# Token loads of the output moved behind the second quarter of the third layer, and fewer idle transposes at the start

## What was changed

The first-half token loads wait for another event: not for the last relu of the second layer, but for the end of the second quarter of the third layer's first half (`p_kg` counts the finished quarters one to three of each half). TensorE has itself waited for all those relus before that quarter. The number of idle transposes behind each of the first four tiles goes from 24 to 10.

```diff
-WARM_LN = 24
+WARM_LN = 10
...
                     for tt in range(4):
                         if half == 0:
-                            e.wait_ge(a_rl, 3 * NSG * (b + 1))
+                            e.wait_ge(p_kg, 6 * b + 2)
                         else:
                             e.wait_ge(s_out[tt], 16 * (2 * b + half))
                         rows = slice(b * 512 + tt * 128, b * 512 + (tt + 1) * 128)
                         e.dma_start(ob[tt][:], dx.ap()[rows, half * 512:half * 512 + 512]).then_inc(s_ob[tt], 16)
```

## The program it belongs to

```python
def reference(x, in_proj_w, out_proj_w, k0, k1, k2, s0, s1, s2):
    xn = _layernorm(x)                      # 8 sequences x 2048 tokens x 1024
    # windowed attention: 16 heads of 64, rotary q and k, a token sees itself and 249 before it
    q, k, v = split(xn @ in_proj_w.T)
    attn = softmax(where(mask, rope(q) @ rope(k).T / 8, -inf))
    s = (attn @ v) @ out_proj_w.T
    # three layers of +1/-1 weights: 2048 -> 4096 -> 4096 -> 1024
    h = s0 * concat([xn, -xn]) @ sign(k0)
    h = s1 * (relu(h) * 2) @ sign(k1)
    h = s2 * (relu(h) * 2) @ sign(k2)
    return x + s * silu(h)
```

## Baseline

| what | value |
|---|---|
| time, median of 3 runs | 1556.61 us (lowest 1551.68) |
| profiled execution, time | 1550.16 us |
| profiled execution, span of its slowest core (core 7) | 1548.6 us |
| spans of the eight cores | 1538.9 to 1548.6 us |
| TensorE busy (core 7) | 1528.5 us (99%) |
| VectorE, ScalarE, GpSimd busy | 714.5, 519.5, 51.9 us |
| tokens for the output | 32 loads of 256 KB, median 6.2 us from issue to landing |
| TensorE's named waits (core 7) | identity matrix 5.9 us, `PT<-P` 5.8 us, a weight conversion 3.2 us |

### Its profile

One profiled execution on the slowest core, in us unless ns is written; L12 is line 12 of the kernel. 1 busy time (PEld: TensorE's weight loads), 2 busy tenths in 40 slices (PEclk: granted clock), 3 DMA queues, 4 the chain that ended last, 5 costly groups with the idle time before them and its releaser, 6 DMA issues.

```text
span 1548.6 us, 31735 instructions; the slowest of 8 cores (1538.9 to 1548.6 us)
## 1 busy us (share of the span) xinstructions
PE 1528.5 (99%) x11680; PEld 1051.5 (68%) x11680; DVE 714.5 (46%) x1760; ACT 519.5 (34%) x1036; POOL 51.9 (3%) x100
## 2 busy tenths in 40 slices
PE   8999999999999999998999999999999999999998
PEld 5447888874444888885444488888544458888843
DVE  6788676731356443442135644344215553333421
ACT  2227767741222333331122333333112233333310
POOL 0000000000000000000000000000010000000000
PEclk9999999999999999999999999999999999999999
DMA  9976777785644888778554467777665547665652
GB/s 237 217 191 220 251 202 249 237 180 139 133 109 109 207 186 193 174 192 136 155 116 113 116 191 199 190 174 192 137 158 129 113 148 168 169 177 169 159 139 76
DMA packets 158280, 261.31 MB, mean 169 GB/s; under 512 B 97584, under 2 KB 97712, under 8 KB 158128
## 3 DMA queue, kind: packets, MB, share of 16 engines
q1 hardware_dynamic: 56880, 195.29, 41.1%
q0 software_dynamic: 11776, 41.95, 15.7%
q10 hardware_dynamic: 89472, 22.03, 9.8%
HBM read 228.82 MB, written 41.94 MB: 175 GB/s over the span
## 4 chain that ended last, share of the span: by engine, by line
PE 95%; DMA 3%; DVE 1%; issue 1%; ACTq 0%; ACT 0%; SPq 0%; DVEq 0%
PE ps L699 50%; PE ps L602 14%; PE ps L722 14%; PE ps L629 7%; PE ps L571 4%; PE ps L615 3%; PE ps L521 2%; DMA PT<-P 2%; PE ps L554 2%; DMA ring<-k 1%; PE ps L536 1%; PE ps L578 0%; PE ps L582 0%; DMA ident<-c_ident 0%; ACTq L841 0%
## 5 line engine op out<-in xcount | busy, mean ns | idle before, releaser
L699 PE MATMUL ps<-h,ring 128*128 128x256 f16 x6400 | 715.0, 273 | 3.2 <-DVE ring L975 3.2
L699 PEld LDWEIGHTS ps<-h,ring 128*128 128x128 fp8e4 x6400 | 620.2, 98 | 89.3 <-issue 18.7
L602 PE MATMUL ps<-xn,ring 128*128 128x512 f16 x1024 | 230.1, 379 | 0.0
L1038 DVE CUSTOM_DVE_ANT_0 T<-ps,mask 128x384 f32<-128x384 f32 (+2 forms) x256 | 121.2, 529 | 228.7 <-PE ps L521 228.7
L722 PE MATMUL ps<-ring,h 128*128 128x512 fp8e4 x1024 | 225.6, 381 | 0.0
L797 ACT ACTIVATE P<-T,mng 128x384 f16<-128x384 f32 (+2 forms) x256 | 149.1, 584 | 142.8 <-DVE mng L1038 140.4
L722 PEld LDWEIGHTS ps<-ring,h 128*128 128x128 f16 x1024 | 100.4, 98 | 120.9 <-issue 2.7
L602 PEld LDWEIGHTS ps<-xn,ring 128*128 128x128 fp8e4 x1024 | 100.2, 98 | 120.8
L863 ACT ACTIVATE h<-ps,sg 128x512 f16<-128x512 f32 x128 | 87.9, 687 | 239.9 <-PE ps L602 239.9
L786 ACT ACTIVATE h<-ob,sg 128x512 f16<-128x512 f32 x96 | 69.1, 721 | 162.7 <-DVE ob L1095 74.5
L629 PE MATMUL ps<-xn,ring 128*128 128x512 f16 x512 | 119.2, 379 | 0.0
(11 more groups left out here) (75 smaller groups left out, 984.1 us busy)
## 6 DMA issues: line engine op xcount, KB each, us to landing
ring<-w1s SPq DMA_DIRECT2D x168, 512.0 KB, 4.1
ring<-wp POOLq DMA_DIRECT2D x64, 512.0 KB, 6.9
ring<-k SPq DMA_DIRECT2D x64, 512.0 KB, 6.0
w1s<-ring SPq DMA_DIRECT2D x32, 512.0 KB, 7.7
w1s<-wS SPq DMA_DIRECT2D x24, 512.0 KB, 7.8
ring<-w0s SPq DMA_DIRECT2D x24, 512.0 KB, 5.4
xb<-x SPq DMA_DIRECT2D x16, 512.0 KB, 6.8
ob<-x POOLq DMA_DIRECT2D x32, 256.0 KB, 6.2
```

The source lines that it names most:

```text
L602: ins = e.matmul(ps[bk][:], w[:, col:col + 128], xn[:, kc * 512:kc * 512 + 512], start=kc == 0, stop=kc == 7)
L699: ins = e.matmul(ps[bk][:, ab * 256:ab * 256 + 256], w[:, (ab * 16 + kc) * 128:(ab * 16 + kc) * 128 + 128], h1[:, form * HF + kc * 256:for ...
L1038: e.tensor_tensor_reduce(Tb[n % 2][:, hh * 384 + f:hh * 384 + 384], ps[2 + 2 * (n % 2) + hh][:, f:384], mask[:, f:384], scale=-0.125, scal ...
```

## Measured

The edit hardly moved the run time (-0.43%).

Over ten executions of each kernel (before, the three above and seven more) the median went from 1552.55 to 1547.88 us; the ratio is 0.9957 with a 95% interval of 0.9940 to 0.9973, that is 4.2 to 9.3 us less.

A forecast was written before the change was run, and what follows sets the result against it. TensorE was taken to bound the kernel nearly everywhere; 9 us from the wait and 0.5 us from the start made about 9.5 us less, from 1551.7 to 1556.6 us to about 1545 us, range 1538 to 1556.

The forecast's parts named there:

- The cause: Second batch, end of second quarter: token loads issued at 716.07 us overlapped the transposed probabilities, and TensorE stood 5.82 us for them.
- The cost of the wait: Second batch: a core without the stall ended at 1538.9 us, core 7 at 1548.6; 9 us counted as gain.
- The transposes should land before they are needed: Second batch: with 1 MB of loads out of the queues until about 726 us, transposed probabilities should arrive in time.
- The start: Program start: dropping 56 idle transposes frees up to 3.5 us of TensorE, but first weights land at 20.02 us; 0.5 us counted.
- The way to slower that I named: Other two batches: tokens issued at the last attention steps delay transposes, 2 x 9.7 us more, about 1576 us; chance 0.02.

## Review

### Why the prediction was nearly right, and where it was off

The forecast was 1545 us with a range of 1538 to 1556; measured were 1547.88 us. The range also held the kernel before (median 1552.55 us), so that the time fell into it says little about the reasons.

**The cause was right, in part.** The prediction said that four token loads of each batch, 1 MB in all, were on their way together with the transposed probabilities, and that TensorE stood for the latter at the end of the second quarter of the third layer. With the loads moved and all 24 idle transposes kept, the kernel took 0.9967 of the time before (0.9954 to 0.9981). With the idle transposes cut and the loads left, it took 0.9999 (0.9986 to 1.0012). The moved loads are the main cause of the gain, and the only one shown. TensorE's waits for transposes, summed over the eight cores of one execution, say the same: 19.9 us before and 19.2 with only the idle transposes cut, but 4.2 with only the loads moved and 4.6 after the whole change. The token loads themselves took 15.9 to 19.4 us on the four late cores before and 4.6 to 5.6 after.

That the wait was worth having is shown by a kernel that left the tokens and the idle transposes alone and put the last attention steps of a batch 5.2 us later. It took 0.9957 (0.9940 to 0.9973). In its profiled execution the transposes took up to 23.3 us as before, no core waited for them, and all cores ended within 1.2 us.

**The size was off.** I forecast 9.5 us less and the medians fell by 4.7 us (by the ratio 6.7 us, interval 4.2 to 9.3). Three terms were mis-sized.

- The cost of the wait: I counted 9 us, from the whole distance between a core with it and one without, 9.7 us (1538.9 and 1548.6 us). Of that, 1.6 us were there before the third layer began: core 7 started it at 712.20 us and core 5 at 710.61. The wait and its slow matmuls cost 8.1 us on core 7: from the first of those attention steps to the third quarter it took 6.98 us instead of 0.8, and the 32 matmuls behind it 8.98 instead of 7.08.
- "The transposes should land before they are needed": this is the step that failed. Moving the tokens took away only part of the delay. In the profiled execution after the change the transposes of core 1 still landed after 24.3 us (median of two), though no token was on its way until 728.20 us, shortly before they landed; the core stood 2.61 us for them and 1.09 us for a relu that came late, then ran 32 matmuls in 8.77 us, and ended 7.2 us behind core 0, of which 1.0 us were there before the third layer began (712.41 and 711.43 us). The metric is the slowest core, so three cores cured of four bring little as long as one remains.
- The start: I counted 0.5 us for 56 idle transposes and got none. The projections began 0.90 us earlier on core 0, but the next stage, whose weights VectorE converts, began only 0.10 us earlier. With 10 idle transposes the slowest of the eight cores reached the third layer of the second batch at 712.4 us (713.7 with that cut alone), with 24 at 712.2 us.

**The way to slower that I named** was that the tokens would delay the transposes in the other batches too. After the change one such wait was seen, 0.51 us on core 6 in the third batch. With the loads alone moved there were two, 0.36 us, and 1.96 us with 32 matmuls in 8.76 us behind it on the core that ended last. But with the idle transposes alone cut and the loads early, two cores stood there too (1.79 and 1.30 us), so it is not shown that the moved tokens cause these waits.

**What is left open**: what makes the transposes slow on some cores and not on others. In the kernel before the same two transposes landed after 24.1 us (median of two) on core 7 and after 7.7 us on core 0, and the one of the next batch's tokens, issued before any of the moved loads, after 13.4 and 6.8 us. So these transfers were slow before the moved loads came. The traces show a pattern that the argument above leaves out. Of two neighbouring cores (0 and 1, 2 and 3, and so on), the one that reached the third layer of the second batch later had the slower transposes in 23 of 24 pairs, over the profiled executions of all six kernels; before, the pairs had 7.7 and 23.8 us, 8.3 and 20.0, 14.3 and 23.0, 8.7 and 24.1. In 25 executions of the kernel before, 60 cores ended above 1544 us, but both cores of a pair only once; if the eight cores were independent of each other it would be about seven times (an estimate from how often each was late). So two neighbours seem to get into each other's way, but no run changes that alone. The Trainium skill, in "DMA: Bandwidth & Descriptors", section "Issuing engines are not separate DMA queues", says that transfers started by ScalarE, SyncE and GpSimd run on the same 16 DMA engines and interleave. The trace agrees: on core 7 of the kernel before the queues of all three were at work from 700 to 735 us, with 21.3%, 32.3% and 34.6% of the engines' time. Which of the other transfers, of the core or of its neighbour, hold the transposes back was not tried.

### What to carry to other kernels

When a late transfer makes the engine that bounds the kernel wait, there are two cures: thin out the traffic ahead of it, or let the consumer come later. Here the second made all cores alike (within 1.2 us in the profiled execution) without touching the traffic, while the first left a shorter wait on some cores. Moving traffic also has a far end: with the same loads one quarter later, and the weight loads that stand behind them in the queue, the last weights came late and no gain was left. Read the spans of all cores before pricing such a wait, and count from the stage where it begins: a difference between cores at the end also holds what was there before.

### What the runs showed of the hardware

A wait cost more than its length, but not always, and its length alone does not tell. On core 3 before, 3.06 us of waiting were followed by 32 matmuls in 9.65 us; with the idle transposes alone cut, 3.35 us on core 7 were followed by 32 in 7.08 us. A core of the same execution as the latter waited 3.65 us and took 8.77 us for them; its mean granted clock was 0.998, that of the other 1.000. With the loads alone moved, 1.96 us were followed by 8.76. The granted clock and busy times of core 1 before, in three stretches (us, length, busy us and number of instructions of each engine, granted clock, DMA share, GB/s):

```profile
727.00:732.00 5.00, 0.24 (x6) 0.27 (x6) 0.00 (x0) 0.00 (x0) 0.00 (x0) 0.97 0.81 170
732.00:735.00 3.00, 3.00 (x13) 1.09 (x10) 0.69 (x1) 0.59 (x1) 0.00 (x0) 0.50 0.66 265
...
736.00:741.00 5.00, 5.00 (x24) 2.25 (x23) 1.08 (x2) 0.00 (x0) 0.00 (x0) 1.00 0.00 2
```

TensorE was busy 0.24 us in the first stretch, and on this core the clock fell only as the work came back: 0.50 from 732 to 735 us with TensorE busy throughout, and 1.00 from 736. On core 7 before it fell during the wait: 1.00 from 726.8 to 730 us and 0.53 from 730 to 732.6, with TensorE idle in both. The Trainium skill, in "TensorE: Matmul & The Clock Gate", section "What's actually happening", lists two states of the clock, 1.2 and 2.4 GHz. The trace agrees here: 0.50 and 1.00 are these two.
